# Attention accumulators in a fused GNN, attention and expert kernel: four heads in 32-column tiles, softmax denominators by their own matmuls

## The diff under test

One step is now one tile of 128 keys with all 4 heads: four score matmuls, four Exp, and four values matmuls, each with 32 stationary columns, into four 32-partition strips of one PSUM bank. The ones beside the values are gone. Denominators have a bank and matmuls of their own, with a stationary of 32 columns of ones: GpSimd adds the probabilities of two successive steps in place, and one set of four matmuls takes the sum; the pairs listed in `DIRECT` (14 of 72) are taken without the addition, by two sets. The result already stands as features by tokens, so the transposes fall away: VectorE inverts the denominators in four pieces (`r0` to `r3`) and multiplies (`yd`). `pb` has six buffers of four heads. `PROJ_AT`, `PROJ_GAP`, `SPREAD`, `AFTER_SHARE` and `DISPATCHES` place the items anew, and the indirect DMAs of the dispatch stand in the order two at a time.

The first residual is written to memory during chunk 1, its room is taken by `w13`, and it is read back behind the first rows of the experts; the sum of residuals, one VectorE instruction of 4096 elements before, is done in 8 pieces in the first steps of the experts.

```diff
-WARM_TAIL = {"to0": 4, "ty": 6, "wo": 4, "ft": 20, "rt": 2, "cu": 22, "experts": 46}
+WARM_TAIL = {"wo": 22, "ft": 20, "rt": 2, "cu": 22, "experts": 46}
-SPREAD = [54, 54, 51, 54, 54, 54, 54, 53]
+SPREAD = [54, 54, 54, 56, 57, 58, 58, 56]
+PROJ_AT, PROJ_GAP = 2, 2
+AFTER_SHARE = 0.6
-PB = 4
+PB = 6
+DIRECT = {0: (0, 1), 1: (0, 2), 2: (1, 3), 3: (1, 4), 4: (4,), 5: (5,), 6: (6,), 7: (4, 9, 15)}
+DISPATCHES = 2
...
-        v1 = sb("v1", [P, TILES, NKV, 2 * HD])
+        v1 = sb("v1", [P, TILES, NKV, HD])
+        one32 = sb("one32", [P, HD])
-        pb = sb("pb", [P, PB, 2, CH])
+        pb = sb("pb", [P, PB, NH, CH])
...
+        def behind_pair(m):
+            out = []
+            if m - 1 >= 0:
+                out += [("values", 2 * m - 2), ("values", 2 * m - 1)]
+                if m - 1 not in direct:
+                    out.append(("add", m - 1))
+            if m - 2 >= 0:
+                out.append(("den", m - 2))
+            for _ in range(DISPATCHES):
+                if waiting:
+                    out.append(waiting.pop(0))
+            return out
...
+# GpSimd: the addition
+                    nc.gpsimd.tensor_tensor(pb[:, even % PB, :, lo:CH], pb[:, even % PB, :, lo:CH],
...
# ScalarE: Exp
-                    if u >= PB:
-                        act.wait_ge(s_pv, u - PB + 1)
+                    if sn >= PB:
+                        act.wait_ge(s_den, (sn - PB) // 2 + 1)
...
# VectorE
+                if kind in DIVIDE[:4]:
+                    k = DIVIDE.index(kind)
+                    dve.wait_ge(s_den, steps_before(c + 1) // 2)
+                    if c:
+                        dve.wait_ge(s_yd, c)
+                    nc.vector.reciprocal(rd[:, P * k:P * k + P], ps[:, SB + 1, P * k:P * k + P]).then_inc(s_rd, 1)
+                    return
+                if kind == "yd":
+                    dve.wait_ge(s_rd, 4 * c + 4)
+                    dve.wait_ge(s_y, c + 1)
+                    nc.vector.tensor_tensor(yT[:, :], od[:, :], rd[:, :], ALU.mult).then_inc(s_yd, 1)
...
-            nc.vector.tensor_tensor(xs[:, :, :], xs[:, :, :], us[:, :, :], ALU.add).then_inc(s_base, 1)
+                if k >= XB - NCH:
+                    if k == XB - NCH:
+                        dve.wait_ge(s_x1b, 16)
+                    own = slice(TPC * (k - XB + NCH), TPC * (k - XB + NCH) + TPC)
+                    nc.vector.tensor_tensor(x1b[:, own, :], x1b[:, own, :], us[:, own, :], ALU.add).then_inc(s_base, 1)
...
# TensorE
-                for j in range(2):
-                    last = nc.tensor.matmul(ps[2 * HD * j:2 * HD * j + 2 * HD, SB + pair, lo:CH],
-                                            v1[:, st_, pair, :], pb[:, u % PB, j, lo:CH],
-                                            start=(st_ == 0), stop=(st_ == TPC * (c + 1) - 1))
+                for h in range(NH):
+                    last = nc.tensor.matmul(ps[HD * h:HD * h + HD, SB, lo:CH], v1[:, key, h // 2, :],
+                                            pb[:, s % PB, h, lo:CH],
+                                            start=(key == 0), stop=(key == TPC * (c + 1) - 1))
                 last.then_inc(s_pv, 1)
+            def denominators(m):
+                c = chunk_of(2 * m)
+                at, n_pairs = m - steps_before(c) // 2, 2 * (c + 1)
+                if at == 0 and c:
+                    pe.wait_ge(s_rd, 4 * c)
+                if m in direct:
+                    pe.wait_ge(s_exp, NH * (2 * m + 2))
+                else:
+                    pe.wait_ge(s_add, adds_before(m + 1))
+                each = (2 * m, 2 * m + 1) if m in direct else (2 * m,)
+                for s in each:
+                    lo = first_column(s)
+                    for h in range(NH):
+                        last = nc.tensor.matmul(ps[HD * h:HD * h + HD, SB + 1, lo:CH], one32[:, :],
+                                                pb[:, s % PB, h, lo:CH],
+                                                start=(at == 0 and s == each[0]),
+                                                stop=(at == n_pairs - 1 and s == each[-1]))
+                last.then_inc(s_den, 1)
```

More of the change, by code:

```diff
@@ L227, in build @@
         ends = sb("ends", [1, NE], mybir.dt.int32)
[L229 to L233, removed]
+        w2s = hT[:, 0:W2S].rearrange("p (e k c) -> p e k c", e=NE, c=C)
         flat = pb[:, :, :, :].rearrange("p a b c -> p (a b c)")
@@ L308, in build, with steps_before, scores_before, chunk_of @@
         s_base = sem("residuals_added")
-        def units_before(c):
-            return sum(2 * TPC * (k + 1) for k in range(c))
+        def steps_before(c):
+            return sum(TPC * (k + 1) for k in range(c))
+        def scores_before(c):
+            return NH * steps_before(c)
+        def chunk_of(sn):
+            return next(c for c in range(NCH) if sn < steps_before(c + 1))
         NORM = ("n1", "n2", "n3", "n4", "hrow")
-        AFTER = ("to0", "to1", "ty", "wo", "sum", "ft", "rt", "rx", "cu")
-        BOTH = ("to0", "to1", "qa", "qb", "ty", "v", "wo", "sum", "kk", "ft", "rt", "rx", "cu")
+        DIVIDE = ("r0", "r1", "r2", "r3", "yd")
+        AFTER = DIVIDE + ("wo", "sum", "ft", "rt", "rx", "cu")
+        PROJECT = ("qa", "qb", "v", "kk")
         def items_of(c):
@@ L358, in build, with adds_before @@
         ORDER = first_items[n_early:] + [("deg", NCH - 1)]
-        last_unit = None
+        N_STEPS = steps_before(NCH)
+        N_PAIRS = N_STEPS // 2
+        direct = {steps_before(c) // 2 + m for c in range(NCH) for m in DIRECT[c]}
+        def adds_before(m):
+            return sum(k not in direct for k in range(m))
+        waiting = []
+        def behind_pair(m):
[10 more added lines that the diff above has]
+            return out
@@ L361, in build @@
         for c in range(NCH):
             its = items_of(c)
[L363 to L377, removed]
@@ L378, in build @@
-        ORDER.append(("values",) + last_unit)
+            n_pairs = 2 * (c + 1)
+            slots = 2 * NH * n_pairs
+            sent = filled = 0
+            turns = list(zip(after_at(c, slots), [(k, c - 1) for k in AFTER])) if c else []
+            for mm in range(n_pairs):
+                m = steps_before(c) // 2 + mm
+                for sn in (2 * m, 2 * m + 1):
+                    for h in range(NH):
+                        ORDER.append(("score", sn, h))
+                        filled += 1
+                        upto = min(len(its), len(its) * filled * 64 // (slots * SPREAD[c]))
+                        ORDER += its[sent:upto]
+                        sent = upto
+                        while turns and turns[0][0] <= filled:
+                            it = turns.pop(0)[1]
+                            ORDER.append(it)
+                            if it[0] == "cu":
+                                waiting += [("dispatch", it[1], n) for n in range(2 * TPC)]
+                ORDER += behind_pair(m)
+                if mm == 0 and c:
+                    ORDER.append(("evacuate", c - 1))
@@ L379, in build @@
+        ORDER += waiting
+        ORDER += [("values", N_STEPS - 2), ("values", N_STEPS - 1), ("evacuate", NCH - 1)]
+        for m in (N_PAIRS - 2, N_PAIRS - 1):
+            if m == N_PAIRS - 1 and m not in direct:
+                ORDER.append(("add", m))
+            ORDER.append(("den", m))
         ORDER += [(k, NCH - 1) for k in AFTER]
+        ORDER += [("dispatch", NCH - 1, n) for n in range(2 * TPC)]
+        NO_BANK = ("score", "values", "add", "den", "evacuate", "dispatch", "sum", "rx", "weights") + NORM[:4] + DIVIDE
@@ L380, in build @@
         ITEM = {}
         for o in first_items[:n_early] + ORDER:
-            if o[0] not in ("unit", "score", "values", "sum", "rx", "weights") + NORM[:4]:
+            if o[0] not in NO_BANK:
                 ITEM[o] = len(ITEM)
@@ L582, in _ @@
                     split(pool, nc.gpsimd, c, 1, NKV * HD)
[L583 to L593, removed]
+                if kind == "add":
+                    even, odd = 2 * c, 2 * c + 1
+                    lo = first_column(odd)
+                    pool.wait_ge(s_exp, NH * (odd + 1))
+                    pool.wait_ge(s_pv, even + 1)
+                    nc.gpsimd.tensor_tensor(pb[:, even % PB, :, lo:CH], pb[:, even % PB, :, lo:CH],
+                                            pb[:, odd % PB, :, lo:CH], ALU.add).then_inc(s_add, 1)
+                if kind == "dispatch":
+                    t, r = o[2] // 2, o[2] % 2
+                    if o[2] == 0:
+                        pool.wait_ge(s_slot, c + 1)
+                        pool.wait_ge(s_cp, c + 1)
+                    pool.indirect_dma_start(
+                        out=x_rows[:, :],
+                        out_offset=bass.IndirectOffsetOnAxis(ap=slot[:, r, t:t + 1].bitcast(mybir.dt.uint32), axis=0),
+                        in_=pay[:, r, t, :], in_offset=None).then_inc(s_disp, 16)
             def store(i, k):
@@ L686, in _ @@
             act.wait_ge(s_adj_pool, POOL_ADDS * NCH)
```

(74 more changed lines are left out.)

148 lines of the change are left out of this document (68 added, 80 removed).

## The computation

```
def _L0_gnn_ref(features, adj, neigh_W, lin_W):
    h = features @ neigh_W.T
    h = adj @ h / (adj.sum(axis=1, keepdims=True) + 1.0)
    return jnp.concatenate([features, h], axis=-1) @ lin_W.T
...
def _L0_ffn_ref(x, ...):
    h = _rmsnorm(x, ln1_w)
    q, k, v = ...                       # 4, 2 and 2 heads of 32; q and k turned by cos and sin
    scores = jnp.einsum('bhtd,bhsd->bhts', q, k) / jnp.sqrt(jnp.float32(HD))
    scores = jnp.where(causal[None, None], scores, jnp.float32(-1e+30))
    att = jax.nn.softmax(scores, axis=-1)
    y = jnp.einsum('bhts,bhsd->bhtd', att, v).transpose(0, 2, 1, 3).reshape(Bx, Tx, Cx)
    x = x + y @ wo.T
    flat = _rmsnorm(x, ln2_w).reshape(-1, Cx)
    probs = jax.nn.softmax(flat @ router_w.T, axis=-1)
    ...                                 # the two largest of 8, normalised: weights
    for e in range(NE):
        hh = jax.nn.silu(flat @ w1[e].T) * (flat @ w3[e].T)
        out = out + weights[:, e:e + 1] * (hh @ w2[e].T)
    return x + out.reshape(Bx, Tx, Cx)
x = x + _L0_gnn_ref(_layernorm(x), adj, ...)
x = x + _L0_ffn_ref(_layernorm(x)[None], ...)[0]
```

## Where the time went without the edit

| | |
|---|---|
| time, median of 3 runs | 1277.73 us (1277.14 to 1283.56) |
| span of the profiled execution | 1281.6 us |
| PE busy | 1152.0 us (90%) |
| DVE busy | 766.3 us (60%) |
| ACT busy | 476.1 us (37%) |
| POOL busy | 399.0 us (31%) |
| chain of waits, share of the span | PE 64%, DVE 8%, issue 2%, ACT 2%, DMA 2% |
| values matmuls (line 1283) | 297.4 us busy in 1152 records |
| score matmuls of the units (line 1410) | 237.0 us busy in 576 records |

### One profiled run, no edit

How to read it: one execution, slowest core, us unless ns; L and a number is a source line. 1 busy time by engine, 2 the same in 40 slices (tenths; PEclk the granted TensorE clock), 3 DMA queues, 4 the chain that set the end, 5 groups by cost and what they waited for, 6 DMA issues and landing times.

```text
span 1281.6 us, 15655 instructions
## 1 busy us (share of the span) xinstructions
PE 1152.0 (90%) x4984; PEld 622.1 (49%) x4985; DVE 766.3 (60%) x1388; ACT 476.1 (37%) x1028; POOL 399.0 (31%) x260
## 2 busy tenths in 40 slices
PE   6998878979899899999999999999999996988892
PEld 4543333434444444444444444444433244888881
DVE  8666985586747686766765675777305023444444
ACT  2200000000154444544545444544566651444440
POOL 8388872876301330122101120020002004343331
PEclk9999889989878999999999899999999997999986
DMA  5576756747301112111001001000000002111116
GB/s 206 209 270 259 252 183 207 264 144 272 121 2 37 52 35 107 38 35 25 23 14 36 13 18 44 1 18 1 1 1 16 3 1 62 56 55 54 55 45 209
DMA packets 45072, 110.22 MB, mean 86 GB/s; under 512 B 8853, under 2 KB 26301, under 8 KB 36541
## 3 DMA queue, kind: packets, MB, share of 16 engines
q1 hardware_dynamic: 39501, 98.21, 22.9%
q0 software_dynamic: 4352, 9.05, 2.1%
q10 hardware_dynamic: 1152, 2.10, 0.4%
HBM read 88.69 MB, written 12.22 MB: 79 GB/s over the span
## 4 chain that ended last, share of the span: by engine, by line
PE 64%; DVE 8%; issue 2%; ACT 2%; DMA 2%; POOL 1%; SPq 1%; POOLq 0%; DVEq 0%; ACTq 0%
PE ps L1283 20%; PE ps L1410 11%; PE ps L1306 11%; PE ps L1472 6%; PE ps L1491 4%; PE ps L1213 3%; DVE mx L1039 3%; PE ps L1483 2%; DMA kst<-result_rows 1%; POOL dispatched_rows L590 1%; PE ps L1316 1%; PE ps L1371 1%; PE ps L1454 1%; PE ps L1342 1%; PE ps L1351 1%
## 5 line engine op out<-in xcount | busy, mean ns | idle before, releaser
L1039 DVE TENSOR_REDUCE mx<-ps 128x1 f32<-128x512 f32 (+3 forms) x576 | 348.8, 641 | 167.6 <-PE ps L1306 133.6
L697 ACT ACTIVATE pb<-ps 128x512 f32<-128x512 f32 (+2 forms) x576 | 297.1, 560 | 312.1 <-PE ps L1410 240.6
L1283 PE MATMUL ps<-pb,v 128*64 128x512 f32 (+3 forms) x1152 | 297.4, 595 | 1.0 <-issue 0.9
L1306 PE MATMUL ps<-kst,qst 96*128 96x512 f32 (+3 forms) x576 | 257.6, 458 | 18.9 <-DVE mx L1039 10.9
L1213 PE MATMUL ps<-ring,gs 128*128 128x512 f32 x512 | 244.6, 617 | 8.5 <-DMA ring<-adj_t 5.6
L1410 PE MATMUL ps<-qst,kst 97*128 97x512 f32 (+2 forms) x576 | 237.0, 438 | 3.5 <-ACT pb L697 2.1
L571 POOL TENSOR_TENSOR acc_p<-acc_p,ring 128x1024 f32<-128x1024 f32 x80 | 200.2, 2502 | 25.6 <-DMA ring<-adj_t 17.6
L1306 PEld LDWEIGHTS ps<-kst,qst 96*128 96x128 f32 x576 | 111.3, 196 | 182.5 <-issue 131.2
L590 POOL DMA_INDIRECT dispatched_rows<-pay,slot x64 | 66.7, 1042 | 422.7 <-DVE slot L1097 405.6
L1410 PEld LDWEIGHTS ps<-qst,kst 97*128 97x128 f32 x576 | 109.1, 197 | 87.3 <-ACT pb L697 67.3
L1213 PEld LDWEIGHTS ps<-ring,gs 128*128 128x128 f32 x512 | 97.0, 197 | 108.5 <-issue 100.3
(11 more groups left out here) (195 smaller groups left out, 1147.4 us busy)
## 6 DMA issues: line engine op xcount, KB each, us to landing
ring<-adj_t SPq DMA_DIRECT2D x64, 1024.0 KB, 4.8
qst<-hl SPq DMA_DIRECT2D x96, 64.0 KB, 2.0
pb<-dispatched_rows SPq DMA_DIRECT2D x72, 66.0 KB, 1.9
kst<-result_rows SPq DMA_DIRECT2D x8, 512.0 KB, 7.6
kst<-hl SPq DMA_DIRECT2D x48, 64.0 KB, 2.0
w<-w_t SPq DMA_DIRECT2D x1, 2728.0 KB
cs<-cos_t SPq DMA_DIRECT2D x8, 256.0 KB, 3.6
cs<-sin_t SPq DMA_DIRECT2D x8, 256.0 KB, 4.4
```

The source lines that it names most:

```text
L697: nc.scalar.activation(pb[:, u % PB, j, lo:CH], ps[:, (2 * u + j) % SB, lo:CH], ACT.Exp, scale=SCALE).then_inc(s_exp, 1)
L1039: nc.vector.reduce_max(mx[:, TPC * h + t, k:k + 1], bank[:, 0:w], X_AXIS).then_inc(free(o), 1)
L1283: last = nc.tensor.matmul(ps[2 * HD * j:2 * HD * j + 2 * HD, SB + pair, lo:CH], v1[:, st_, pair, :], pb[:, u % PB, j, lo:CH], start=(st_ = ...
L1306: last = nc.tensor.matmul(bank[:, 0:w], qst[0:STACK, c % QS, h, P * t:P * t + P], kst[0:STACK, h // 2, CH * k:CH * k + w], start=True, sto ...
```

## A guess before measuring

The prediction took TensorE to bound 450 to 1035 us. Savings on sets, transposes and one dispatch, together 56 to 83 us, say 70, less 11 us of waits, took 1277.7 to about 1219 us, range 1198 to 1250 us.

## On the chip

The edit cost 2.3% of the run time.

The changed kernel takes 1308.9 us (median of 4 runs, 1304.92 to 1318.41) against 1280.31 us of the kernel before (median of 4): a ratio of 1.0227, 95% interval 1.018 to 1.0274. It is slower by 2.3%; the interval leaves open whether by more than 2%. Ratios use the fast executions of a kernel alone, which leaves some out in one experiment only (2, sets apart). The profiled executions span 1302.8 and 1281.6 us.

A forecast was written before the change was run, and what follows sets the result against it.

The forecast's parts named there:

- Four 32-column tiles overlap as two 64-column tiles do: Values and denominators on TensorE: one set of four matmuls takes 1.01 us, at worst 1.15 us.
- The rival that they would not overlap: Values and denominators on TensorE: a set costs 2.02 us, about 1427 us in all; chance of slower 0.10.
- What leaves PE is 37 to 64 us of sets and 15 us of transposes: TensorE in the attention: net 37 to 64 us saved on values and denominators, 15 us on transposes.
- There the time is TensorE's, and what leaves PE leaves the span: From 450 to 1035 us: PE is busy 568.9 of 585 us, so its savings shorten the span.
- Waits of 6 us for the additions and 5 us for VectorE: Added back: some 6 us for additions and dispatches in chunk 7, 5 us for VectorE and the refilled order.
- GpSimd has room for an addition: Chunk 7: an addition of 2048 columns takes 5.0 us and barely fits a pair of steps of 5.7 us.
- Moving the sum of residuals off the dispatch: Dispatch: one took 5.16 us against 0.96 beside the residual sum on DVE; moving the sum saves 4 us.

The follow-up runs named there:

- 2, sets apart: The changed kernel with maxima spread also between the sets and one set of values behind every four score matmuls: 1306.06 us, ratio 1.0117.

## Looking back

### Why the prediction was wrong

The forecast was 1219 us with a range of 1198 to 1250; measured were 1308.9 us. The main cause is the order in which the new work stands: in bursts of eight score matmuls with their maxima, then about 3 us of values and denominators in a row. A set below is the four 32-column matmuls of one step, half clock is 1.2 of 2.4 GHz, and the attention is the stretch from the first score matmul to the last values. Among the scores TensorE outruns VectorE and waits, and behind such stretches its clock falls. Three measurements carry this. With GpSimd's additions left out in both (the denominators then lack a part), the kernel took 1308.4 us in the order of the change and 1259.1 us with sets and maxima spread evenly: 49 us for the order alone. The kernel before, with its unchanged work put into bursts of two units, took 1317.2 instead of 1282.5 us. And 14 dummy matmuls in each wait of one kind, added to the changed kernel, took 40 us of half clock away.

In the kernel as it stands the order and GpSimd's additions hide each other:

| | with the additions | without them |
|---|---|---|
| order of the change | 1308.9 us | 1308.4 us |
| sets and maxima spread | 1306.1 us | 1259.1 us |

Either one mended alone gives 3 us or less (6 us by the four executions behind the ratio); both together give 50. And even these 50 us are not the whole miss of 90: at 1259.1 us some 40 us are left to the forecast. There the attention still had 59 us of idle time against 30 of the kernel before, and 101 us at half clock against 48, with the waits for one instruction of VectorE ahead of the router's transposes, `pay`, as large as ever (24.8 us). How much of the 40 us each is worth was not measured.

1. "Four 32-column tiles overlap as two 64-column tiles do." Right. At full clock two sets of four take 1.92 us, 0.96 us each, just under the 1.01 to 1.15 us forecast. The Trainium skill states the rule, in "TensorE: Matmul & The Clock Gate", Part 3, The mechanism: tiles of 32x32 of the array can hold different weights and compute different output slices at the same time, and the span is about one matmul's duration and some 4 ns for each further tile; by that rule, the trace agrees (0.96 us for four tiles, 1.01 us for two). The rival that they would not overlap, at 1427 us, did not come.

2. "What leaves PE is 37 to 64 us of sets and 15 us of transposes." Right in size. The sets went from 297.4 to 163.4 + 86.6 = 250.0 us of busy time, 47 us less, part of it at half clock. (1.01 to 1.15 us times 144 and 86 sets is 145 to 166 and 87 to 99 us; the sum had 149 to 165 and 84 to 95, a difference of a few us.) In the attention PE was busy for 664.9 us before and 648.5 after; with half of the time at half clock taken off (24 and 87 us) that is 641 and 562 us of work at full clock, an estimate of 79 us less. It is an upper figure, since part of the time at half clock was idle.

3. "There the time is TensorE's, and what leaves PE leaves the span." This is the step that failed. It held only while the maxima and the Exp were fed as evenly as before. The 79 us came back as some 39 us of idle time (30 to 69.5 us) and up to 63 us of clock (125 us more at half clock), so the attention grew by 23 us. The prediction took the clock as given, "nearly full", and put nothing into its sum for it, though the clock changes with how the work stands. The trace before had a warning: its clock fell where PE had waited, for example to 0.50 for 10.2 us at 706.8 us, in a wait of 2.25 us for `pay`, with PE busy for 3.38 of the 5.3 us before. (Columns: length; busy time and instructions of PE, PEld, DVE, ACT, POOL; clock; DMA share and GB/s.)

```profile
701.50:706.80 5.30, 3.38 (x12) 1.26 (x10) 4.01 (x7) 2.67 (x4) 2.15 (x3) 1.00 0.09 22
706.80:717.00 10.20, 9.88 (x29) 5.51 (x29) 3.09 (x8) 4.87 (x8) 1.32 (x1) 0.50 0.16 39
```

4. "Waits of 6 us for the additions and 5 us for VectorE." The kinds were right and the second was far too small. PE waited 4.0 us for an addition, once, at the very end. In the attention its waits behind VectorE became 35 short ones for maxima (16.0 us, 0.6 before), 22.0 us for `pay` (15.3 before, 7 waits in both) and 7.9 us for `mred`, a maximum over maxima (5.3 before). With 14 dummy matmuls put into each of the `pay` waits the time at half clock fell from 173 to 133 us and the median was 1298.2 us; the interval of its ratio overlaps that of the changed kernel. That each drop of the clock was caused by the wait just before it is read from the traces; only this one kind of wait was filled. The kind of work beside the gap matters too: in the kernel before, PE was busy for only 1.72 of 3.4 us at 816 us, between values matmuls, and the clock stayed at full.

5. "The tiles themselves lower the clock" was a rival after the result. No run takes the tiles away alone, but three readings speak against it. With the same number of 32-column tiles the time at half clock was 183 us in the order of the change and 101 us spread, both without the additions. From 1010 to 1050 us, where the sets fill nearly half of PE's time, the clock is 1.00 and PE is busy for 37.7 of 40 us. And ahead of 20 of 23 falls no such tile had run for microseconds.

```profile
1010.00:1050.00 40.00, 37.68 (x216) 13.12 (x212) 19.72 (x26) 24.83 (x50) 23.86 (x6) 1.00 0.00 1
```

6. "GpSimd has room for an addition." It took 4.57 us for 2048 columns (the median; 5.0 forecast) and fits. What was missed is whom it blocks. In the order of the change that costs nothing measurable: without the additions the time was 1308.4 us. But once sets and maxima are spread the additions cost 43 to 47 us (1302.6 us for the four executions behind the ratio, 1306.1 for all ten, against 1259.1 us), because they then meet VectorE's instructions: 17 of these took 1.4 us or more, and none without the additions. So the even order and the additions don't go together as they stand; spreading alone gave 1306.1 us, with the sets still in pairs even 1328.4 us. That second order was not run without the additions. An order that spreads the sets and yet keeps the additions clear of VectorE's instructions was not tried.

7. Smaller terms. Moving the sum of residuals off the dispatch worked: eight dispatches of about 1 us, and from the last output projection to the end 8.6 us less, 4 of them forecast. The end of the attention was left out of the sum and costs 7 us: an addition, the last denominators (2.36 us) and 22 dummy matmuls (4.67 us) stand between the last values and the projection, 11 us instead of 4.

### What to carry to other kernels

When work is taken off the engine that bounds a stage, look at the order of what stays: if two followers (here VectorE with 0.68 us for each maximum, ScalarE with 0.6 us for each Exp) are fed by one engine through three buffers each, they want their work evenly, and regrouping it in larger blocks can cost more than the work saved. Count idle time of TensorE twice, once for itself and once for the clock that may fall behind it, and test a change of work and its change of order apart, for example by putting the old work into the new order. Before giving GpSimd long instructions, list those of VectorE that read two operands from SBUF or copy within it, and where they will stand.

### What the runs showed of the hardware

- TensorE's clock fell to 1.2 GHz behind stretches in which it was only partly idle (busy for 5.5 of 6.8 us), and stayed there for 3.4 to 10.2 us each time; this happened 23 times in 550 us of the changed kernel. It did not fall behind every such stretch: in the kernel before, with values matmuls beside the gaps, PE was busy for 2.25 and 1.72 of 3.4 us and the clock stayed at 1.00.
- An addition of GpSimd stops some instructions of VectorE until it ends and leaves others alone. A multiplication of two SBUF operands took 4.06 us instead of 0.69, a cast 4.88 instead of 0.51; 456 maxima, which read PSUM, took 681 ns with the additions and 681 ns without. The Trainium skill states this, in "SBUF — State Buffer", section Who interferes with whom: VectorE and GpSimd share a pair of SBUF ports; a VectorE instruction with two SBUF inputs contends there with a GpSimd instruction that reads SBUF, copies and casts can do so in their fast modes, and a reduction never does on trn2. The traces agree.
- The other way round, beside a sum of 4.40 us on VectorE a dispatch of GpSimd took 5.16 us in the kernel before, against 0.96 us of its neighbours; with the sum moved all eight took about 1 us.
- RECIPROCAL on 128x128 elements took VectorE 943 ns, against 206 ns for 128x8 in the kernel before: the 28 of them in the attention are 26 us of VectorE's time, where the 16 narrow ones had taken 3.3 us in the whole kernel.
